# The order of ScalarE's work in an attention step

## The edit

ScalarE's part of a step is put in another order. Before: spreading of the values for tile i-2, keep_context(i-5), eviction of the transposed weights of tile i-2, exponential of tile i-1. After: exponential of tile i-1, keep_context(i-5), eviction of tile i-2, spreading of tile i-2. The waits stay with their instructions; the other engines' programs are the same.

```diff
                 if is_step(i, 0):
                     act.activation(warm[:], half[:], ACT.Exp)
+                if on(1):
+                    act.wait_ge(z_done, i)
+                    if on(3):
+                        act.wait_ge(et_ps, i - 2)
+                    act.activation(e_sb[:, other, :], z_sb[:, other, :], ACT.Exp, scale=1.0 / math.sqrt(HD)).then_inc(e_done, 1)
+                if on(5):
+                    keep_context(i - 5)
+                if on(2):
+                    act.wait_ge(et_ps, i - 1)
+                    if on(4):
+                        act.wait_ge(o_ps, i - 3)
+                    act.activation(et[:, slot, :, :].rearrange("p (f h) n -> p f (h n)", f=2), et_ps_t, ACT.Copy).then_inc(et_done, 1)
                 if on(2):
                     if on(4):
                         act.wait_ge(o_ps, i - 3)
...
                     for h in range(POOL_HEADS, HG):
                         last = spread_values(act, h, i - 2, slot)
                     last.then_inc(vblk_act, 1)
-                if on(5):
-                    keep_context(i - 5)
-                if on(2):
-                    act.wait_ge(et_ps, i - 1)
-                    if on(4):
-                        act.wait_ge(o_ps, i - 3)
-                    act.activation(et[:, slot, :, :].rearrange("p (f h) n -> p f (h n)", f=2), et_ps_t, ACT.Copy).then_inc(et_done, 1)
-                if on(1):
-                    act.wait_ge(z_done, i)
-                    if on(3):
-                        act.wait_ge(et_ps, i - 2)
-                    act.activation(e_sb[:, other, :], z_sb[:, other, :], ACT.Exp, scale=1.0 / math.sqrt(HD)).then_inc(e_done, 1)
```

## The computation

```python
content_score = jnp.einsum('bthd,bshd->bhts', q + u_bias, k)
pos_score = _rel_shift(jnp.einsum('bthd,phd->bhtp', q + v_bias, p))
score = (content_score + pos_score) / math.sqrt(dh)
attn = jax.nn.softmax(score, axis=-1)
ctx = jnp.einsum('bhts,bshd->bthd', attn, v).reshape(b, t, d)
return ctx @ Wout.T + bout
```

## Where the time went without the edit

| | |
|---|---|
| three timed runs | 443.69, 444.49, 446.95 us |
| profiled execution | 443.97 us, span 442.2 us |
| busy share of the span | PE 95%, DVE 80%, ACT 52%, POOL 47% |
| granted TensorE clock, mean | 0.992 |
| 225 to 300 us: exponentials (L598) | 29, 631 ns each |
| 225 to 300 us: subtractions (L494) | 29, 1048 ns each |
| 225 to 300 us: idle before L494 | 17.4 us |
| 180 to 300 us: PEld before L1112, L1126, L1134, L1153, put down to issue | 7.1, 5.7, 5.1, 3.8 us |

### One profiled run, no edit

One profiled execution on the slowest core, in us unless ns is written; L12 is line 12 of the kernel. 1 busy time (PEld: TensorE's weight loads), 2 busy tenths in 40 slices (PEclk: granted clock), 3 DMA queues, 4 the chain that ended last, 5 costly groups with the idle time before them and its releaser, 6 DMA issues.

```text
span 442.2 us, 18995 instructions
## 1 busy us (share of the span) xinstructions
PE 417.9 (95%) x7182; PEld 328.1 (74%) x7182; DVE 355.7 (80%) x1493; ACT 229.3 (52%) x625; POOL 208.4 (47%) x400
## 2 busy tenths in 40 slices
PE   8989999999999999998879997898999999999996
PEld 8879999888888888886445565665577767766774
DVE  4797888887787778777656787887799999999994
ACT  2426666544544454444478776776344444444442
POOL 4345555444544553443366667775243344334331
PEclk9999999999999999999699999999999999999999
DMA  7894333365346477653255553430000000000000
GB/s 226 241 286 144 101 89 86 92 171 158 102 129 167 121 198 203 176 140 102 73 155 145 125 137 101 123 77 1 9 18 14 19 18 14 20 19 19 13 20 24
DMA packets 53770, 45.07 MB, mean 102 GB/s; under 512 B 4876, under 2 KB 43696, under 8 KB 53552
## 3 DMA queue, kind: packets, MB, share of 16 engines
q1 hardware_dynamic: 52992, 43.62, 35.3%
q10 hardware_dynamic: 688, 0.23, 0.2%
HBM read 31.16 MB, written 10.58 MB: 94 GB/s over the span
## 4 chain that ended last, share of the span: by engine, by line
PE 85%; DMA 5%; issue 4%; DVE 2%; ACT 2%; SPq 1%; POOL 1%; ACTq 0%; DVEq 0%; POOLq 0%
PE psum L1200 8%; PE psum L1184 6%; PE psum L1185 6%; PE psum L952 6%; PE psum L1040 6%; PE psum L953 6%; PE psum L1093 5%; PE psum L1192 4%; PE psum L1112 3%; PE psum L1134 3%; PE psum L1179 3%; PE psum L1013 3%; PE psum L1022 3%; PE psum L1153 3%; PE psum L1070 2%
## 5 line engine op out<-in xcount | busy, mean ns | idle before, releaser
L442 POOL TENSOR_TENSOR arena<-arena,half 128x1 f32<-128x1 f32 x32 | 17.5, 547 | 88.4 <-DVE arena L746 88.4
L500 POOL TENSOR_TENSOR arena<-arena,half 128x1 f32<-128x1 f32 x32 | 17.5, 548 | 77.0 <-DVE arena L916 77.0
L952 PE MATMUL psum<-arena 128*128 128x129 f32 x256 | 49.6, 275 | 0.5 <-DMA arena<-in_ctx_main 0.5
L953 PE MATMUL psum<-arena 128*128 128x129 f32 x256 | 49.5, 274 | 0.0
L792 DVE SCALAR_TENSOR_TENSOR arena<-row_sb,arena,psum 128x128 f32<-128x128 f32 x128 | 35.9, 343 | 14.4 <-PE psum L1040 14.2
L527 ACT ACTIVATE pos_st<-psum 128x512 f32<-128x512 f32 x32 | 19.1, 597 | 51.4 <-PE psum L1093 51.3
L494 POOL TENSOR_TENSOR arena<-arena 128x512 f32<-128x512 f32 x32 | 33.5, 1048 | 21.3 <-POOL v_blk L329 11.2
L1200 PE MATMUL psum<-w_sb,arena 128*128 128x128 f32 x320 | 41.2, 275 | 2.0 <-ACT arena L609 1.7
L1200 PEld LDWEIGHTS psum<-w_sb,arena 128*128 128x128 f32 x320 | 38.3, 191 | 4.0 <-ACT arena L609 2.2
L952 PEld LDWEIGHTS psum<-arena 128*128 128x128 f32 x256 | 40.3, 197 | 0.7 <-DMA arena<-in_ctx_main 0.7
L953 PEld LDWEIGHTS psum<-arena 128*128 128x128 f32 x256 | 38.7, 191 | 0.0
(11 more groups left out here) (152 smaller groups left out, 1184.2 us busy)
## 6 DMA issues: line engine op xcount, KB each, us to landing
arena<-in_ctx_main SPq DMA_DIRECT2D x31, 512.0 KB, 4.7
pos_scratch<-pos_st SPq DMA_DIRECT2D x32, 256.0 KB, 3.0
pos_sb<-pos_scratch SPq DMA_DIRECT2D x128, 64.0 KB, 2.2
k_blk<-k_all SPq DMA_DIRECT2D x64, 32.0 KB
out_x<-x_all SPq DMA_DIRECT2D x32, 64.0 KB, 1.6
pos_sb<-in_mask SPq DMA_DIRECT2D x1, 1028.0 KB, 9.1
w_sb<-in_weights SPq DMA_DIRECT2D x1, 964.0 KB, 6.3
arena<-piece_scratch SPq DMA_DIRECT2D x60, 9.1 KB
```

Source lines behind the costliest of these rows:

```text
L952: mm(o, c_sb[:, slot, b, 0, 0:D], c_sb[:, slot, b, 0, :], start=n == 0, stop=False)
L953: mm(o, c_sb[:, slot, b, 1, 0:D], c_sb[:, slot, b, 1, :], start=False, stop=False)
```

## On the chip

Slower: a run takes 1.5% more time than it did.

| | before | after |
|---|---|---|
| median of 5 timed runs | 444.49 us (442.04 to 446.95) | 451.05 us (450.65 to 452.65) |
| profiled execution | 443.97 us, span 442.2 | 451.97 us, span 450.2 |
| mean granted clock of it | 0.992 | 0.985 |

The ratio is 1.015, with a 95% interval of 1.0115 to 1.0185: the change makes the kernel 1.5% slower. An execution that is over 1.5% longer than the fastest of its kernel, which here came at a mean granted clock of 0.966 to 0.973, is left out of every ratio.

What follows compares the result with a forecast made beforehand. It took engines waiting for one another in turn as the bound, with a new two-step loop through the context copy. 444.5 us plus 6.8 (6.3 for 21 steps, 0.5 for five earlier) gave 451.3, predicted as 451 us, range 446 to 457.

Steps and rivals of the forecast that it cites:

- The cause it named: Attention steps: keep_context waits behind the exponential, which waits for GpSimd's subtraction, holding TensorE's projection; 2.65 us a step against 2.35.
- the longer steps of tiles 11 to 31: Attention, step 11 to 32: 21 steps, each 0.30 us longer, cost 6.3 us.
- The loop of two steps: Attention: a new loop through subtraction, exponential, context copy and projection takes 5.20 us, 2.60 per step, taken as 2.65.
- The step before: Attention before the change: 17 exponentials from 260 to 300 us, so 2.35 us a step.
- the steps up to tile 11: The five steps before step 11, about 3 us each with positions and their copy: 0.1 us more each, 0.5 us.
- Nothing behind the attention gives this back: After the attention: no time lost in it is regained, so the sum has no term there.
- The gain foretold for the other side: Attention: copy never held, step falls to GpSimd's 2.2 us, 3 us won, 441.3 us; faster by over 1%: 0.10.
- a loop of exponential, transposes, eviction and exponential: Shortest attention steps before: 0.63, 0.63 and 0.60 us plus small gaps make 2.0 us; the change breaks this loop.

Runs made afterwards that it cites:

- four late orders: Kernel after 451.05 us; the same unchanged again 452.84 us; its order only from step 6 on 453.81 us; its context copy moved behind the eviction 465.46 us.
- second profile of the kernel before: The kernel before run again unchanged and profiled a second time: 445.25 us in the median of 10 runs.

## Review

### Why the prediction was right

The prediction was 451 us and slower, the measured time 451.05 us. The cause it named holds. That the number came out to the microsecond is luck: the sum had 6.3 us for the longer steps of tiles 11 to 31, where the traces have 3 to 4 us, and terms that it had left out made up for it: a lower clock, and a last wait of the same kind behind the last addition.

**The main cause, shown.** The change puts the copy of the turned context out of PSUM (keep_context) behind an exponential that must wait for GpSimd's subtraction. TensorE's projection waits for that copy, and the product with the values and the next scores stand behind the projection in TensorE's order. With that copy alone put back ahead of the exponential, and all else left as the change has it, the kernel took 445.31 us, against 445.88 us of the kernel before on the same chip. After the change, the weight load of TensorE's projection waited up to 1.2 us for the copy; with it put back, 0.2 us at most. With the copy moved one place further back still, behind the eviction of the transposed weights, the two runs at a clock like that of the kernel after took 459.59 and 462.47 us.

**Why the projection waits.** For its data the projection of a tile needs that tile's copy alone, but its wait asks for the copy of the next tile as well. In the code the projection's output and the turned context are parts of one PSUM bank, and, as I read it, the wait is there so that TensorE doesn't write the bank while ScalarE reads it. The Trainium skill, "PSUM — Partial Sum Buffer", section "PSUM bank collisions raise a hardware error", asks for just this: guard by bank and quadrant, not by address. No run here shows a collision; the trace shows what the guard costs when the copy is late. No run moved the two to different banks.

**The loop of two steps.** It was foretold as addition, maximum, subtraction, exponential, context copy, projection, product, scores, addition, at 5.20 us for two steps. The trace after shows this chain. From tile 11 to 31 two steps together took 4.98 to 5.84 us, 5.26 us in the mean. In a round of 4.98 us (additions at 268.82 and 273.80 us) the two pieces shorter than foretold are the handovers: the copy began 0.53 us behind the start of the exponential and not 0.63, and from its start to the next addition it is 273.80 - 271.98 = 1.82 us and not 1.90. The longer rounds have "issue" gaps of TensorE in them. With such gaps it was to be 2.65 us a step, and it was 2.63 and 2.66 us.

**The step before was mis-sized.** The prediction took 2.35 us a step, from 17 exponentials in a stretch of 40 us. The stretch cut the count at its ends. Between the additions of tile 11 and tile 31 the two profiles of the kernel before show 2.48 and 2.45 us. So a step became 0.15 to 0.21 us longer and not 0.30, and the 21 steps gave 3 to 4 us, where the sum had 6.3.

**What filled the gap.** In the pair of profiles with the same length of half clock at the start of the attention (spans 444.5 and 450.2 us), the 5.7 us are: 1.0 us before the first addition of the attention, which the change doesn't touch; 0.2 us up to tile 11; 3.7 us from tile 11 to 31; 0.8 us behind it. The prediction had 0.5 us for the steps up to tile 11 and nothing for the stretch behind. That last stretch was 143.8 to 143.9 us in all four profiles where the context copy is ahead of the exponential, and 144.7 to 149.8 us in the four where it is behind. The 0.8 us at full clock are one more wait of the same kind, as the attention runs out: the second projection behind the addition of tile 31 began 2.47 us after that addition before, and 3.48 us after it with the change, its weight load having waited 1.21 us for the context copy:

```profile
308.16 0.63 ACT L582 ACTIVATE arena<-arena 128x512 f32<-128x512 f32 x1 [1.13 <-POOL arena L494]
308.69 0.26 ACT L572 ACTIVATE arena<-psum 128x128 f32<-128x128 f32 x1
309.00 0.30 PEld L1142 LDWEIGHTS psum<-w_sb,arena 128*128 128x128 f32 x2 [1.21 <-ACT arena L572]
```

In three of the four late orders the clock also fell for some microseconds behind that point, to a mean of 0.79 to 0.93 over 306 to 330 us. "Nothing behind the attention gives this back" was true, but it took a little more.

**The clock.** At a mean granted clock of 0.984 to 0.988 the kernel before took 445.8 us and the kernel after 451.0 us, in the medians of 21 and 6 runs: 5.2 us. The medians of all first runs are 6.6 us apart. The rest, about 1.3 us, is left to the clock, of which the prediction said nothing, and to the chance of five runs: 15 of 42 runs of the kernel before had a mean of 0.991 or more and none of 9 runs of the kernel after. So few runs after the change suggest that it makes a full clock rarer, and don't prove it.

**The gain foretold for the other side did not come.** The prediction said that the shortest steps are a loop of exponential, transposes, eviction and exponential, 2.0 us, and that the change breaks it; as the strongest way to a faster kernel it had 2.2 us a step and 441.3 us. The loop is there in the rows, but TensorE's own work is as long: 1.97 us a step. With the loop broken and the context copy in its old place, the shortest steps were still 2.01 us and the mean 2.46 us, as before. In both kernels most of the chain that ended last, from tile 11 to 31, is TensorE's own work and its "issue" gaps, and some 6 us of it, in steps of 2.0 to 2.3 us, led through VectorE. Chains of equal length stood side by side, and the prediction had read only one.

**What holds the mean step at 2.46 us.** The large gaps put down to "issue" before TensorE's weight loads, 0.5 to 1.4 us in the first profile of the kernel before, come at even distances, counted in matmuls:

| gap in the kernel before, at us | behind | matmuls since the last |
|---|---|---|
| 253.62 | 21 of the 32 of the scores | |
| 258.57 | 2 of the scores | 123 |
| 262.97 | about 15 of the 32 of the product | 123 |
| 266.93 | 3 of the 4 transposes | 124 |
| 271.00 | 18 of the scores | 124 |
| 276.23 | 31 of the product | 123 |
| 284.62 | the context transpose | 247 |

They stand behind the same matmuls in the second profile of the kernel before, with the context copy put back, and with the copy of the values alone moved; and after the change those at 257.88, 263.16 and 276.29 us do too, with 0.35 to 0.71 us, while others are lost in the waits for the copy. So a part of the new loop's cost falls where TensorE would have stood anyway. An even distance in TensorE's own program speaks against a wait for another engine; what it is was not tested.

**The copy of the values.** It was said to be of no account by being left out of the sum. Moved alone to the end of ScalarE's step, the kernel took 445.46 us, against 445.88 us of the kernel before on the same chip.

**What stays open.** Why the half-clock stretch at the start of the attention was 7 us in one execution and 14 us in another of the same kernel; whether the late copy makes the longer one, or a second one behind the attention, likelier; and what the gaps at "issue" are.

### What to carry to other kernels

When an instruction is moved in the order of an engine, write down for each one that now stands behind it who waits for it and how soon: a short copy that the busiest engine needs in the same step must not stand behind an instruction that waits for a slow one. Walk that new chain around until it closes, and divide by the steps it spans. Before counting on the gain from a broken loop, add up the own work of each busy engine per step; if one is as long as the loop, nothing is won. And measure a step from the start of one instruction to the same one many tiles later, not by a count in a window. Where an engine stands still without a reason in the trace, note behind how many of its own instructions it does so.

### What was not expected of the hardware

TensorE's clock at the start of the attention was granted at half, 1.2 GHz, for about 7 us in one execution of the kernel before and for about 14 us in another; with it the time from the addition of tile 0 to that of tile 3 grew by 2.8 us (9.43 and 12.19 us). In both, TensorE had not been busy at all from 209 to 210 us, as the cross attention ended, and the clock fell between 210 and 212 us. Before the clock rose at 217 us in the first, TensorE had been busy for 3.97 of the 4 us from 213 us on. In the second it was 3.48 of the same 4 us and 0.34 of the one from 221 us on, and the clock rose at 225 us. The Trainium skill, "TensorE: Matmul & The Clock Gate", section "Part 1: The HAM clock gate", has the same two levels, and the traces agree, with 0.5 and 1.0 in the windows wholly inside either stretch. The page also says that in back-to-back matmuls the change to the full clock comes at the same moment to within half a microsecond from run to run; here, in the middle of a kernel with idle stretches between its matmuls, the two moments lay 8 us apart.

A copy of ScalarE directly behind an exponential began 0.53 us after the exponential's start, though the exponential is shown as 0.63 us long (271.98 and 271.45 us in the profile after), and the eviction behind that copy began 0.16 us after the start of the copy, which is shown as 0.26 us long. So in these rows two neighbours of one engine overlap by 0.1 us, and a move between them is worth a little less than the durations say. It isn't so of every pair: the copy of the values began 0.62 us after the start of an eviction of 0.59 us (270.06 and 269.44 us).
